# Rounding the context ahead of the query in the first stage, and spreading a chunk's maximum entries over its tiles

### Which function is being tuned?

```
# layer 0: one head of width 128
x = x + softmax((LN(x) Wq + bq) (ctx Wk)^T / sqrt(128)) (ctx Wv + bv) Wo + bo
x = x + experts(LN(x))                       # 8 experts, top 2
# layer 1: 16 heads of width 64
q = LN(LN(x)) w_q ; k, v = split(ctx w_kv)
x = x + tanh(gate) * (softmax(q k^T / 8) v w_out + b_out)
x = x + ternary feed-forward(LN(x))
```

### What does the change do?

In the first stage VectorE's two casts of the context (and the copy of its tail) come ahead of the split of q, and GpSimd starts its differences when the first half of the context has landed, waiting for the second half only at the chunk that needs it. In layer 1 the eight maximum entries of a chunk's four tiles are dealt 2, 2, 2, 2 instead of 1, 2, 3, 2: the first tile takes `second` and `third`, the third tile has no `third`.

```diff
@@ prepare, GpSimd @@
-            pool.wait_ge(ctx_ready, 1)
+            pool.wait_ge(ctx_in[0], 16)
             for c in range(KCH):
                 at, width = c * BANK, chunk_width(c)
+                if at + width > half:
+                    pool.wait_ge(ctx_in[1], 16)
@@ prepare, VectorE @@
-            dve.wait_ge(q_ready, 1)
-            dve.tensor_copy(g.q_hi[:, :], q[:, :]).then_inc(q_hi_ready, 1)
-            dve.wait_ge(q_hi_ready, 1)
-            dve.tensor_tensor(g.q_lo[:, :], q[:, :], g.q_hi[:, :].bitcast(F32), ALU.subtract)
             dve.wait_ge(ctx_in[0], 16)
             dve.tensor_copy(g.ctx_r[:, 0:half], g.ctxT[:, 0:half])
             dve.wait_ge(ctx_in[1], 16)
             dve.tensor_copy(g.ctx_tail[:, :], g.ctxT[:, TILES * P:NK])
             dve.tensor_copy(g.ctx_r[:, half:NK], g.ctxT[:, half:NK]).then_inc(ctx_ready, 1)
+            dve.wait_ge(q_ready, 1)
+            dve.tensor_copy(g.q_hi[:, :], q[:, :]).then_inc(q_hi_ready, 1)
+            dve.wait_ge(q_hi_ready, 1)
+            dve.tensor_tensor(g.q_lo[:, :], q[:, :], g.q_hi[:, :].bitcast(F32), ALU.subtract)
@@ entries_at @@
-    return ((None, 8 * b, None), (8 * b + 1, 8 * b + 2, None), (8 * b + 3, 8 * b + 4, 8 * b + 5),
+    return ((None, 8 * b, 8 * b + 1), (8 * b + 2, 8 * b + 3, None), (8 * b + 4, 8 * b + 5, None),
             (8 * b + 6, 8 * b + 7, None))[i]
```

### What does the profiler show before the change?

How to read it: one execution, slowest core, us unless ns; L and a number is a source line. 1 busy time by engine, 2 the same in 40 slices (tenths; PEclk the granted TensorE clock), 3 DMA queues, 4 the chain that set the end, 5 groups by cost and what they waited for, 6 DMA issues and landing times. The chain is left out here.

```text
span 2393.5 us, 37986 instructions
## 1 busy us (share of the span) xinstructions
PE 2296.4 (96%) x12683; PEld 1231.0 (51%) x12683; DVE 1771.7 (74%) x3226; ACT 1582.6 (66%) x2243; POOL 1024.8 (43%) x901
## 2 busy tenths in 40 slices
PE   6899798989999999999999999999999999999996
PEld 3788695544444444444444444444444444444445
DVE  6788415768887888788888887888788788876663
ACT  5676336867776777677767776776777677765551
POOL 5100120015454545444554454455445445457880
PEclk9999899989999999999999999999999999999997
DMA  2000215420000000000000000000000000000002
GB/s 71 1 1 1 65 36 191 181 102 18 14 12 19 23 14 17 14 27 14 12 19 23 14 17 14 23 19 12 14 28 14 16 23 14 17 14 28 18 8 88
DMA packets 81757, 75.07 MB, mean 31 GB/s; under 512 B 4856, under 2 KB 65048, under 8 KB 81184
## 3 DMA queue, kind: packets, MB, share of 16 engines
q1 hardware_dynamic: 81568, 72.67, 9.2%
HBM read 41.71 MB, written 30.95 MB: 30 GB/s over the span
## 5 line engine op out<-in xcount | busy, mean ns | idle before, releaser
L1277 POOL TENSOR_TENSOR den<-den,p_ring 128x416 f32<-128x416 f32 (+1 forms) x800 | 948.0, 1188 | 826.3 <-ACT p_ring L1438 826.3
L1438 ACT ACTIVATE p_ring<-banks_d 128x1024 f32<-128x1024 f32 (+1 forms) x816 | 827.7, 1023 | 145.4 <-PE banks_d L1298 114.4
L1546 DVE TENSOR_TENSOR den<-den,p_ring 128x608 f32<-128x608 f32 (+1 forms) x800 | 823.7, 1040 | 39.5 <-ACT p_ring L1438 35.1
L1312 PE MATMUL banks_d<-p_ring,v 128*64 128x512 f32 (+1 forms) x3264 | 827.1, 610 | 0.0
L1522 DVE CUSTOM_DVE_ANT_0 rise<-banks_d,rise 128x512 f32<-128x512 f32 x672 | 462.1, 688 | 244.5 <-PE banks_d L1335 240.9
L1448 ACT ACTIVATE rise<-banks_d 128x512 f32<-128x512 f32 x672 | 401.0, 597 | 232.1 <-PE banks_d L1335 231.5
L1298 PE MATMUL banks_d<-q,kk 64*128 64x512 f32 x3264 | 533.3, 402 | 0.0
L1298 PEld LDWEIGHTS banks_d<-q,kk 64*128 64x128 f32 x3264 | 300.1, 186 | 99.5 <-ACT p_ring L1438 29.2
L1312 PEld LDWEIGHTS banks_d<-p_ring,v 128*64 128x64 f32 (+1 forms) x3264 | 182.8, 135 | 320.5 <-issue 239.2
L1298 PE MATMUL banks_d<-q,kl 64*128 64x512 f32 x1632 | 327.3, 391 | 0.0
L1335 PE MATMUL banks_d<-ahead,q 64*128 64x512 f32 x1344 | 306.3, 445 | 6.4 <-DVE q L1535 3.0
(11 more groups left out here) (257 smaller groups left out, 2223.5 us busy)
## 6 DMA issues: line engine op xcount, KB each, us to landing
v_scratch<-v_stage SPq DMA_DIRECT2D x100, 256.0 KB, 2.0
v<-v_scratch SPq DMA_DIRECT2D x96, 256.0 KB
o_scratch<-o_raw SPq DMA_DIRECT2D x8, 512.0 KB, 4.0
o_all<-o_scratch SPq DMA_DIRECT2D x8, 512.0 KB, 7.4
up<-in_c_fc SPq DMA_DIRECT2D x8, 256.0 KB, 2.7
down<-in_c_proj SPq DMA_DIRECT2D x8, 256.0 KB, 3.1
ctxT<-in_ctxT SPq DMA_DIRECT2D x1, 1602.0 KB, 11.4
ctxT<-in_ctxT SPq DMA_DIRECT2D x1, 1600.0 KB, 7.9
```

Of the source, the lines that this page charges most:

```text
L1277: pool.tensor_tensor(acc, acc, new, ALU.add).then_inc(den_pool, 1)
L1312: last = pe.matmul(o_banks[rows, h, :], v[0:keys, ci % VRING, t % 4, rows], p_ring[0:keys, G % RING, head * BANK:(head + 1) * BANK], start ...
L1438: act.activation(p_ring[0:keys, G % RING, :].rearrange("p (b n) -> p b n", b=2), s_banks[0:keys, 2 * h:2 * h + 2, :], ACT.Exp, scale=scale ...
L1546: dve.tensor_tensor(acc, acc, new, ALU.add).then_inc(den_vector, 1)
```

### How fast was the old version?

| what | value |
|---|---|
| time, median of 3 (lowest to highest) | 2394.97 us (2390.13 to 2395.66) |
| profiled execution: its time, its span | 2395.56 us, 2393.5 us |
| granted TensorE clock, mean | 0.981 |
| TensorE busy (matmuls) | 2296.4 us (96%) |
| VectorE busy | 1771.7 us (74%) |
| ScalarE busy | 1582.6 us (66%) |
| GpSimd busy | 1024.8 us (43%) |
| first half of the context: issued, from issue to landing | 2.87 us, 7.9 us |
| second half of the context: issued, from issue to landing | 3.35 us, 11.4 us |

### What was predicted before the run?

It took the first stage's entries as paced by VectorE and layer 1 as bound by a nearly full TensorE. Sum: 2394.97 - 6.2 (first stage) + 0.5 (moved entry) = 2389.3 us, range 2383.0 to 2395.0.

### Did it help?

New time over old: 0.9974, so close to no change.

| | before | after |
|---|---|---|
| time, median of 6 runs each (lowest to highest) | 2394.16 us (2390.13 to 2395.66) | 2387.60 us (2383.83 to 2391.28) |
| profiled execution: its time, its span | 2395.56 us, 2393.5 us | 2386.84 us, 2384.8 us |
| granted TensorE clock, mean | 0.981 | 0.982 |
| TensorE, VectorE, ScalarE, GpSimd busy | 2296.4, 1771.7, 1582.6, 1024.8 us | 2295.7, 1773.7, 1583.7, 1035.5 us |

The ratio is 0.9974 with a 95% interval of 0.9963 to 0.9985: 6.6 us less at the medians.

The account below looks back on a forecast made before the run.

Parts of the forecast that it names:

- After the change the projected query, not the differences, ends the wait for the first entry: First stage: GpSimd starts near 11 us, needs some 4.2 us for two chunks, so qp comes last.
- The first entry at 22.8 us, with 0.5 us taken off for engines that slow each other: First stage: first entry 6.7 us earlier, less 0.5 us if GpSimd and the casts slow each other and q's rounding slips.
- The stage ends as much earlier as it begins its entries: First stage: the entries stay paced by VectorE, so the earlier start carries through to the stage's end.
- the too small term: First stage: 0.5 us taken off the gain because GpSimd running beside the casts may delay the rounding of q.
- The 6.2 us of the sum: First stage: the predicted gain, 6.7 us less 0.5 us for engines slowing each other.
- TensorE streams the same matmuls in layer 1, so moving an entry costs 0.5 us and wins nothing: Layer 1 loop: TensorE busy 889.93 of 900 us, so 0.5 us charged for tiles where VectorE also inverts sums.
- the rival of 2414 us: Layer 1: extra entry stalls TensorE 0.3 us in the first tile of some 84 chunks, 25 us; slower given 0.08.
- The sign of the 0.5 us: Layer 1: moving one entry to a chunk's first tile was charged as a 0.5 us loss in all.
- 2389.3 us, same rather than faster: Whole kernel: forecast time 2389.3 us, with chances 0.34 faster, 0.58 same, 0.08 slower.
- a gain of 0.3% (7.2 us): Whole kernel: more than this needs TensorE's slow start of entries to shorten too, or smoother tiles to win; faster 0.34.

### Why was the prediction right, and where its terms were off?

The main cause of the measured 6.6 us is the new order of VectorE in the first stage. Before, VectorE sat idle for 5.02 us until q came, split it, and only then rounded a context whose second half had landed near 14.8 us (3.35 + 11.4); GpSimd's differences between neighbouring key tiles hung on that, and TensorE's first maximum entry (two matmuls that give scores for the row maxima) on them, at 29.54 us. With the casts put into the idle time the first entry runs at 23.76 us, and the stage ends 6.5 us earlier (68.53 to 61.99 us). With VectorE's casts moved alone the kernel became 5.7 us shorter (2395.02 to 2389.32; by the interval of its ratio 2.6 to 7.4 us) and the stage ended 6.0 us earlier; with the whole change to the first stage and the old entries it became 5.0 us shorter (2390.04). With GpSimd's early start alone it became 2.4 us shorter, which its interval does not tell from none; with the new entries alone 0.9 us in one comparison and 2.9 in another, neither clear of none.

Point by point:

- *After the change the projected query, not the differences, ends the wait for the first entry.* Right: the wait was released by ScalarE's qp. This is what GpSimd's early start does. Without it the differences end the wait, at 23.90 us, while qp was done at 22.26. But it buys little: with it the first entry ran at 22.24, 23.46 and 23.76 us in three executions, and no comparison of times shows a gain from it on top of the moved casts (5.0 us with it, 5.7 without).
- *The first entry at 22.8 us, with 0.5 us taken off for engines that slow each other.* The mechanism was right and its size too small. The entry came at 23.76, so 0.96 us were lost. Some 0.57 us of it come from q, which ScalarE had ready at 20.23 instead of 19.66 us, since the scaling of LN started 0.25 us earlier but took 2.96 instead of 2.14 us beside GpSimd; 0.41 us come from the rounding of q (1.10 instead of 0.69). The prediction had looked for the loss in slower casts of the context that would hold up the rounding of q; they ended at 19.70 us, still 0.5 us ahead of q. The loss differs between executions. Where the context landed at 11.34 instead of 10.39 us, the same code had its first entry at 22.24, 1.52 us earlier: 0.63 us come from a q that was ready earlier, 0.40 from its rounding (0.70), and 0.48 from the two matmuls that project it, which took 0.74 instead of 1.22 us. That last part is not the landing: the profile shows a granted clock of 1.00 for both, and why they differ stays open.
- *The stage ends as much earlier as it begins its entries.* Nearly: 5.8 us at the first entry became 6.1 over the entries and 6.5 at the end, since the sixteen small matmuls at the stage's end took 3.28 instead of 3.68 us in this execution. With the new first stage and the old entries they took 3.68. Around them the mean granted clock was 0.59 in the one and 0.50 in the other execution, so these 0.4 us are the clock and not the change. That they made up for the too small term is luck. The 6.2 us of the sum are between the two.
- *TensorE streams the same matmuls in layer 1, so moving an entry costs 0.5 us and wins nothing.* That the loop is full and no stall of 0.3 us per chunk appears was right, and with it the rival of 2414 us fell (such a stall in each of 84 chunks). The sign of the 0.5 us was wrong by the traces: an undisturbed pair of heads takes 231.50 instead of 231.76 us, 1.8 us in seven pairs. Before, in the fourth tile of a chunk, VectorE's part of the sum of exponentials met GpSimd's part and took 1.27 us. So its maximum came 0.19 us late, and the tail (the maximum over the last 260 keys), which waits for it, some 0.11 us late, 56 times. With the new entries the parts do not meet, the sum takes 0.79 us, and the maximum is not late. It is so in all 56 tails of the four traces with the old entries and of the four with the new ones, among them two in which the entries alone were changed. The prediction looked only at waits charged to VectorE, 0.9 us; these were charged to the weight loads and ScalarE, 51.4 us in all and 45.4 after. About two thirds of these 6.0 us are given back: the second chunk of a pair grew from 17.22 to 17.59 us, the third and fourth by some 0.1 us each, and the wait between pairs from 1.08 to 1.22 us. That the second chunk grew by VectorE's inversions of sums meeting the extra entry is argued from their place, not tried.
- *2389.3 us, same rather than faster.* Measured 2387.6, 1.7 us under it and inside the range. That it is so close is in part luck: the traces give 6.5 us in the first stage and 1.8 us in the loop, 8.3 us, where the sum had 6.2 - 0.5 = 5.7 us and the medians show 6.6. The prediction took a gain of 0.3% (7.2 us) for one that needed something more; the first comparison put it at 0.26%, a second, on another chip, at 0.41%. Which side of 0.3% it lies on is open.

What stays open: whether the longer wait between pairs makes TensorE lose its clock more often there. The chunk behind a pair's start takes some 18.5 to 18.7 us, or 20 where TensorE's granted clock is at the lower level for a part of it. In the four traces with the old entries 9 of 24 such chunks were slow, in the four with the new ones 13 of 24. One more in each run would cost 1.5 us by estimate, about what the medians lack of the 8.3 us, but so few do not tell it from chance. The mean clock over the runs does not decide it either (0.9792 beside 0.9811 in one comparison, 0.9804 beside 0.9798 in the other).

### What carries over to other kernels?

Look at an in-order engine that waits idle for one input while work that others wait for, and whose inputs have landed, stands behind the wait: exchanging the two is worth the whole chain behind them, up to the next input. Starting a helper engine earlier is worth only what is left after the delay that it causes its partner, and the price falls on whatever the partner engine does at that moment, also on steps ahead of the moved ones. Where VectorE falls behind in a full TensorE loop, the wait may be booked on another engine's name, so compare the idle time of each line and not only the waits charged to VectorE.

### What did the runs show of the hardware?

VectorE and GpSimd stretched each other, up to several times for the shorter one. GpSimd's rounding of 512 columns took 0.61 us alone and 2.09 us beside VectorE's cast of the context. VectorE's eight scalings took 2.14 us alone, and 2.96 and 3.40 us with GpSimd starting in their midst. The Trainium skill (SBUF — State Buffer, section "Who interferes with whom") says that a VectorE cast or tensor_scalar in a two-port mode and any GpSimd instruction exclude each other for the length of the instruction that came first. By that rule GpSimd's cast, ready at 15.86 us, had to wait for VectorE's cast, which ran until 17.48 us, and with its own 0.61 us would end at 18.09 us; it ended at 17.95 us, so the trace agrees to some 0.15 us. In layer 1 VectorE's part of a sum (128x608) took 0.79 us alone and 1.27 us where GpSimd's part ran for the first 0.6 us of it.

When the first half of the context lands differs between executions by 0.95 us (10.39, 10.40, 10.91 and 11.34 us in four), and here that decided whether VectorE's eight scalings were slowed: by 0.8 and 1.3 us at the first two, and not at 10.91 us, where only GpSimd's first copy of 0.29 us fell beside them, nor at 11.34 us, when they were done.

TensorE's clock is not the same at the same instruction in each execution. The stretch behind a pair's start, in the kernel after, at a mean granted clock of 0.64, and the corresponding one of the kernel before, at 1.00:

```profile
975.50:978.00 2.50, 2.50 (x13) 1.89 (x13) 0.69 (x1) 1.68 (x3) 0.00 (x0) 0.64 0.36 105
```

```profile
983.20:985.70 2.50, 2.50 (x19) 1.95 (x18) 0.83 (x2) 2.00 (x4) 0.00 (x0) 1.00 0.35 104
```

Thirteen matmuls instead of nineteen in the same 2.5 us. Ahead of it, in both, TensorE had waited some 1.1 to 1.2 us between the pairs and then run matmuls on four rows, so this alone does not decide it. Each such stretch costs about 1.5 us (a pair that starts with one takes 233.0 us in the kernel after, others 231.5), so the number of them, 2 to 4 in the six pair starts of each trace, moves a time by up to 3 us, nearly half of what this change is worth.
